# Turning the diagonal blocks of a triangular system on VectorE instead of on TensorE and ScalarE

**Profile.** One profiled execution on the slowest core, in us unless ns is written; L12 is line 12 of the kernel. 1 busy time (PEld: TensorE's weight loads), 2 busy tenths in 40 slices (PEclk: granted clock), 3 DMA queues, 4 the chain that ended last, 5 costly groups with the idle time before them and its releaser, 6 DMA issues. The chain is left out here.

```text
span 3314.7 us, 76183 instructions
## 1 busy us (share of the span) xinstructions
PE 2469.0 (74%) x32343; PEld 1667.2 (50%) x32383; DVE 1874.3 (57%) x3465; ACT 1550.5 (47%) x2673; POOL 1128.1 (34%) x1387
## 2 busy tenths in 40 slices
PE   3688775779567877577947787758895778875888
PEld 2466664226356666423635666642363566664235
DVE  4666654735557664474455766457346466645734
ACT  3555542652445553265245465336425445533642
POOL 2455554100246464400024555440003455544000
PEclk9798887879669787788967888878796689887879
DMA  1000000010000000001000000000100000000010
GB/s 53 2 2 2 2 3 1 1 44 1 14 2 2 3 2 3 1 1 44 1 14 2 2 2 2 3 1 1 44 6 9 2 2 2 2 2 1 1 43 7
DMA packets 34671, 27.33 MB, mean 8 GB/s; under 512 B 4990, under 2 KB 33670, under 8 KB 34310
## 3 DMA queue, kind: packets, MB, share of 16 engines
q1 hardware_dynamic: 34310, 22.23, 2.5%
HBM read 20.13 MB, written 2.10 MB: 7 GB/s over the span
## 5 line engine op out<-in xcount | busy, mean ns | idle before, releaser
L977 DVE SCALAR_TENSOR_TENSOR conv_acc<-conv_in,taps,conv_acc 128x512 f32<-128x512 f32 x576 | 552.5, 959 | 276.9 <-ACT conv_acc L790 262.9
L1569 DVE TENSOR_REDUCE row_max<-max_ps 128x2 f32<-128x1024 f32 x256 | 299.7, 1219 | 84.5 <-PE max_ps L1411 83.6
L1553 ACT ACTIVATE probs<-sT_ps 128x512 f32<-128x512 f32 x512 | 266.3, 612 | 79.7 <-PE sT_ps L1443 79.7
L509 PE MATMUL conv_ps<-hT,w_kqv 128*128 128x259 f32 x768 | 261.4, 472 | 11.3 <-ACT conv_in L784 8.7
L526 PE MATMUL work_ps<-ident,conv_in 128*128 128x128 f32 x768 | 143.5, 318 | 141.9 <-ACT conv_in L805 115.8
L1156 POOL TENSOR_TENSOR kq_ss<-kq_ss,minus_half 128x16 f32<-128x16 f32 x48 | 144.5, 3010 | 251.1 <-DVE kq_ss L988 250.6
L1443 PE MATMUL sT_ps<-q_T,k_T 64*128 64x512 bf16 x512 | 178.7, 444 | 52.6 <-ACT probs L1553 40.6
L805 ACT ACTIVATE conv_in<-conv_acc 128x512 f32<-128x512 f32 x192 | 120.7, 628 | 206.4 <-DVE conv_acc L977 205.8
L1743 ACT ACTIVATE gate_silu<-gate_ps 128x512 f32<-128x512 f32 x144 | 85.6, 597 | 264.9 <-PE up_ps L1710 264.4
L1659 POOL TENSOR_TENSOR st_c<-st_c,minus_half 128x4 f32<-128x4 f32 x8 | 9.5, 1192 | 551.2 <-DVE st_c L1677 551.2
L526 PEld LDWEIGHTS work_ps<-ident,conv_in 128*128 128x128 f32 x768 | 100.2, 161 | 184.8 <-ACT conv_in L805 144.7
(11 more groups left out here) (315 smaller groups left out, 5610.9 us busy)
## 6 DMA issues: line engine op xcount, KB each, us to landing
gate_up_w<-in_L_ffn_e_gate SPq DMA_DIRECT2D x4, 1024.0 KB, 5.5
gate_up_w<-in_L_ffn_e_up SPq DMA_DIRECT2D x4, 1024.0 KB, 7.9
down_w<-in_L_ffn_e_down SPq DMA_DIRECT2D x8, 512.0 KB, 8.7
x<-in_L_attn_hidden_states SPq DMA_DIRECT2D x8, 256.0 KB, 4.4
out<-h_ffn SPq DMA_DIRECT2D x16, 128.0 KB, 2.5
w_kqv<-in_L_attn_Wv SPq DMA_DIRECT2D x1, 768.0 KB
wg<-in_L_attn_Wg SPq DMA_DIRECT2D x1, 768.0 KB
wo<-in_L_attn_Wo SPq DMA_DIRECT2D x1, 768.0 KB
```

The source lines that it names most:

```text
L509: m = pe.matmul(cv[:, s, 0:PAD + N], t.w[:, w * 128:(w + 1) * 128], t.hT[:, s, start:start + PAD + N], start=True, stop=True)
L977: ve.scalar_tensor_tensor(out=ac[:, b % 2, :, :], in0=pre[:, b % 2, :, j:j + N], scalar=t.taps[:, w, j:j + 1], in1=ac[:, b % 2, :, :], op0 ...
L1553: a.activation(pt[:, M % PR, e, :], sc[n % RING][:, :], ACT.Exp).then_inc(exp_ok, 1)
L1569: v.tensor_reduce(mx[:, s, q, h:h + 2], mb[u % 2][:, :, :], AX, ALU.max).then_inc(max_ok, 1)
```

**Old kernel.**

| what | before |
|---|---|
| time, median of 3 (us) | 3295.23 |
| time of the profiled execution (us) | 3316.27 |
| its span (us) | 3314.7 |
| TensorE products, busy (us, share) | 2469.0 (74%) |
| VectorE | 1874.3 (57%) |
| ScalarE | 1550.5 (47%) |
| GpSimd | 1128.1 (34%) |
| window 272 to 340 us of the delta net: TensorE, VectorE, ScalarE, GpSimd busy (us) | 56.95, 43.25, 41.45, 35.49 |
| the products of `select`, number | 4096 (2048 instructions of the program) |

**Task.**

```python
h = _layernorm(x) * (1 + ca) + sa
# _gated_delta_net(h, ...):
q = silu(causal_conv(h @ Wq)); k = silu(causal_conv(h @ Wk)); v = silu(causal_conv(h @ Wv))
gk = -exp(A_log) * softplus(h @ Wgk + dt_bias); beta = sigmoid(h @ Wb + b_b)
q = l2norm(q) * DK ** -0.5; k = l2norm(k)
def step(S, (qt, kt, vt, bt, gt)):            # a scan over the positions
    S = S * exp(gt)
    delta = (vt - einsum('bhk,bhkv->bhv', kt, S)) * bt
    S = S + einsum('bhk,bhv->bhkv', kt, delta)
    return S, einsum('bhk,bhkv->bhv', qt, S)
x = x + ga * (rmsnorm(o) * g_norm_weight * silu(h @ Wg)) @ Wo
x = x + gb * _ffn(layernorm(x) * (1 + cb) + sb)   # attention and experts
```

**Patch.**

`select`, its ScalarE copy and its place in the ring of PSUM banks are gone. VectorE turns one 32x32 block of each system per quarter of the partitions: four block transpositions of 32 partitions x 1024 elements per unit. They read `aa` with a stride of 64 elements and write `a32`, of which `a16` is now a view of the two 16x16 diagonal blocks. `a32` lies over parts of `tnT`, `tt32`, `tn32` and `xs`, hence the waits on `y2_ps` and `diag_act`. The marks get one value per unit, but all four are equal and rounded from those before, except that `sel_mm` and `sel_out` give way to `pick` (10.318). The new loop over `ring` keeps jobs of a kind in order, so that `first_merge_T` (15.114) now comes ahead of `first_merge_N` (14.974, raised to 15.115).

```diff
-    a16, t16 = (inv[:, at:at + 512].rearrange("p (i b j) -> p i b j", i=BASE, b=2) for at in (0, 512))
+    t16 = inv[:, 512:1024].rearrange("p (i b j) -> p i b j", i=BASE, b=2)
+    a32 = inv[:, 1152:2176].rearrange("p (i j) -> p i j", i=32)
+    a16 = inv[:, 1152:2208].rearrange("p (b z) -> p b z", b=2)[:, :, 0:512].rearrange("p b (i j) -> p i b j", i=BASE)[:, :, :, 0:BASE]
...
-        ring += [(B + M["sel_mm"], "sel", u, 0), (B + M["x1_mm"], "x1", u, 0)]
+        ring += [(B + M["x1_mm"][u], "x1", u, 0)]
...
+    latest = {}
+    for k, (mark, kind, u, n) in enumerate(ring):
+        latest[kind] = max(mark, latest.get(kind, mark - 1) + 0.001)
+        ring[k] = (latest[kind], kind, u, n)
     ring.sort()
...
-            def select(u):
-                o = bank("sel", u, 0)
-                pe.wait_ge(kk_used, 6 * (u + 1))
-                if u == 0:
-                    pe.wait_ge(fixed, 1)
-                emptied(pe, "sel", u, 0)
-                for i in range(BASE):
-                    for b in range(2):
-                        for q in range(4):
-                            m = pe.matmul(o[quarter[q], (2 * i + b) * BASE:(2 * i + b + 1) * BASE],
-                                          aa[quarter[q], :, 32 * (q % 2) + BASE * b + i],
-                                          t.ident[quarter[q], 32 * q + BASE * b:32 * q + BASE * (b + 1)], start=True, stop=True)
-                m.then_inc(sel_ps, 1)
...
             def inverses():     # ScalarE
                 for u in range(UNITS4):
-                    yield P * u + M["sel_out"]
-                    a.wait_ge(sel_ps, u + 1)
-                    if u:
-                        a.wait_ge(y2_ps, 2 * u)
-                    a.activation(a16[:, :, :, :].rearrange("p i b j -> p (i b j)"), bank("sel", u, 0)[:, :],
-                                 ACT.Copy).then_inc(a16_ok, 1)
...
             def inverses():     # VectorE
                 for u in range(UNITS4):
+                    yield P * u + M["pick"][u]
+                    ve.wait_ge(kk_used, 6 * (u + 1))
+                    if u:
+                        ve.wait_ge(y2_ps, 2 * u)
+                        ve.wait_ge(diag_act, 2 * u)
+                    else:
+                        ve.wait_ge(fixed, 1)
+                    for q in range(4):
+                        ve.transpose(a32[quarter[q], :, :].rearrange("p i j -> p (i j)"),
+                                     aa[quarter[q], :, 32 * (q % 2):32 * (q % 2) + 32].rearrange("p k i -> p i k")).then_inc(a16_ok, 1)
...
-                            g_.wait_ge(a16_ok, u + 1)
+                            g_.wait_ge(a16_ok, 4 * (u + 1))
```

More of the change, by code:

```diff
@@ L315 @@
 M = dict(
[L316 to L325, removed]
@@ L326 @@
-    fixtures=-0.265, seg_in=3.289, decays=4.546, decay_step=-12.54, key_pow=3.357, key_ends=4.832, unit=7.601,
-    substitute=10.232, sub_step=0.189, expand=5.019, o_square=1.881, o_norm=1.983, tail=0.819)
+    z_mm=(-8.1469, -8.1469, -8.1469, -8.1469), stat_mm=(0.061, 0.061, 0.061, 0.061),
+    conv_mm=(-0.119, -0.119, -0.119, -0.119), tok_mm=(1.7178, 1.7178, 1.7178, 1.7178),
+    v_mm=(1.6953, 1.6953, 1.6953, 1.6953), seg_mm=(3.7968, 3.7968, 3.7968, 3.7968),
+    seg_step=(0.211, 0.211, 0.211, 0.211), key0_mm=(4.0478, 4.0478, 4.0478, 4.0478),
@@ new lines @@
+    key1_mm=(4.4441, 4.4441, 4.4441, 4.4441), key2_mm=(5.6874, 5.6874, 5.6874, 5.6874),
+    kk0_mm=(5.0151, 5.0151, 5.0151, 5.0151), kk1_mm=(5.1514, 5.1514, 5.1514, 5.1514),
+    x1_mm=(14.7828, 14.7828, 14.7828, 14.7828), y10_mm=(15.1142, 15.1142, 15.1142, 15.1142),
+    y11_mm=(14.9736, 14.9736, 14.9736, 14.9736), x20_mm=(15.3112, 15.3112, 15.3112, 15.3112),
+    x21_mm=(15.3656, 15.3656, 15.3656, 15.3656), y20_mm=(15.9932, 15.9932, 15.9932, 15.9932),
+    y21_mm=(16.0727, 16.0727, 16.0727, 16.0727), turn0_mm=(2.8814, 2.8814, 2.8814, 2.8814),
@@ new lines @@
+    turn1_mm=(2.9166, 2.9166, 2.9166, 2.9166), out_mm=(3.3322, 3.3322, 3.3322, 3.3322),
+    gate_mm=(-0.7209, -0.7209, -0.7209, -0.7209), state_mm=(-0.1367, -0.1367, -0.1367, -0.1367),
+    solve_mm=(0.3521, 0.3521, 0.3521, 0.3521), update_mm=(0.7651, 0.7651, 0.7651, 0.7651),
+    z_act=(-8.0908, -8.0908, -8.0908, -8.0908), stat_act=(-7.3906, -7.3906, -7.3906, -7.3906),
+    conv_in=(0.3284, 0.3284, 0.3284, 0.3284), conv_init=(-1.7033, -1.7033, -1.7033, -1.7033),
+    conv_silu=(1.032, 1.032, 1.032, 1.032), tok_out=(1.8925, 1.8925, 1.8925, 1.8925),
@@ new lines @@
+    v_out=(1.7244, 1.7244, 1.7244, 1.7244), squares=(-0.3688, -0.3688, -0.3688, -0.3688),
+    seg_exp=(4.0987, 4.0987, 4.0987, 4.0987), key0_out=(4.423, 4.423, 4.423, 4.423),
+    key1_out=(4.8643, 4.8643, 4.8643, 4.8643), key2_out=(5.8065, 5.8065, 5.8065, 5.8065),
+    x1_out=(14.4095, 14.4095, 14.4095, 14.4095), diagonal=(15.7327, 15.7327, 15.7327, 15.7327),
+    x20_out=(15.7084, 15.7084, 15.7084, 15.7084), x21_out=(10.3951, 10.3951, 10.3951, 10.3951),
+    y20_out=(16.2809, 16.2809, 16.2809, 16.2809), y21_out=(16.4635, 16.4635, 16.4635, 16.4635),
@@ new lines @@
+    gate_silu=(-0.4838, -0.4838, -0.4838, -0.4838), u_out=(0.5487, 0.5487, 0.5487, 0.5487),
+    o_out=(1.1068, 1.1068, 1.1068, 1.1068), turn0_out=(3.2267, 3.2267, 3.2267, 3.2267),
+    turn1_out=(-3.4163, -3.4163, -3.4163, -3.4163), z_vec=(0.0266, 0.0266, 0.0266, 0.0266),
+    l_vec=(-3.5105, -3.5105, -3.5105, -3.5105), stat_vec=(-0.9815, -0.9815, -0.9815, -0.9815),
+    taps=(0.7156, 0.7156, 0.7156, 0.7156), norms=(3.4652, 3.4652, 3.4652, 3.4652),
+    normalise=(3.9649, 3.9649, 3.9649, 3.9649), kk0_out=(5.6922, 5.6922, 5.6922, 5.6922),
@@ new lines @@
+    kk1_out=(-2.1323, -2.1323, -2.1323, -2.1323), flip=(13.2709, 13.2709, 13.2709, 13.2709),
+    y1_out=(15.4458, 15.4458, 15.4458, 15.4458), residual=(-0.2006, -0.2006, -0.2006, -0.2006),
+    new_state=(1.5618, 1.5618, 1.5618, 1.5618), variance=(2.4085, 2.4085, 2.4085, 2.4085),
+    gated=(-1.1568, -1.1568, -1.1568, -1.1568), projected=(3.7756, 3.7756, 3.7756, 3.7756),
+    fixtures=(-0.2654, -0.2654, -0.2654, -0.2654), seg_in=(3.2893, 3.2893, 3.2893, 3.2893),
+    decays=(4.5455, 4.5455, 4.5455, 4.5455), decay_step=(-12.5397, -12.5397, -12.5397, -12.5397),
@@ L328 @@
+    key_pow=(3.3572, 3.3572, 3.3572, 3.3572), key_ends=(4.8319, 4.8319, 4.8319, 4.8319),
+    unit=(7.6011, 7.6011, 7.6011, 7.6011), substitute=(10.2318, 10.2318, 10.2318, 10.2318),
+    sub_step=(0.1892, 0.1892, 0.1892, 0.1892), expand=(5.0185, 5.0185, 5.0185, 5.0185),
+    o_square=(1.8805, 1.8805, 1.8805, 1.8805), o_norm=(1.9833, 1.9833, 1.9833, 1.9833), tail=(0, 0, 0, 0.8189),
+    pick=(10.3181, 10.3181, 10.3181, 10.3181))
 HU = 6
@@ L415, in after @@
     def after(g):
-        return when(g) + (M["tail"] if g >= CHUNKS - HALF else 0.0)
+        return when(g) + M["tail"][g // HALF]
     ring = []
@@ L420, in delta_net @@
         B = P * u
-        ring += [(B + b + M["tok_mm"], "tok", u, b) for b in range(6)]
-        ring += [(B + b + M["v_mm"], "v", u, b) for b in range(6, 12)]
+        ring += [(B + b + M["tok_mm"][u], "tok", u, b) for b in range(6)]
+        ring += [(B + b + M["v_mm"][u], "v", u, b) for b in range(6, 12)]
         for n in range(3):
-            ring += [(B + M["seg_mm"] + M["seg_step"] * n, "seg", u, n)]
-            ring += [(B + 2 * n + M[f"key{k}_mm"], "key", u, 3 * n + k) for k in range(3)]
-            ring += [(B + 2 * n + M[f"kk{r}_mm"], "kk", u, 2 * n + r) for r in range(2)]
-        ring += [(B + M["sel_mm"], "sel", u, 0), (B + M["x1_mm"], "x1", u, 0)]
-        ring += [(B + M[f"y1{m}_mm"], "y1", u, m) for m in range(2)]
-        ring += [(B + M[f"x2{m}_mm"], "x2", u, m) for m in range(2)]
-        ring += [(B + M[f"y2{m}_mm"], "y2", u, m) for m in range(2)]
-    for g in range(CHUNKS):
-        ring += [(after(g) + M[f"turn{j}_mm"], "turn", g, j) for j in range(2)]
-        ring += [(after(g) + M["out_mm"], "out", g, 0)]
+            ring += [(B + M["seg_mm"][u] + M["seg_step"][u] * n, "seg", u, n)]
+            ring += [(B + 2 * n + M[f"key{k}_mm"][u], "key", u, 3 * n + k) for k in range(3)]
+            ring += [(B + 2 * n + M[f"kk{r}_mm"][u], "kk", u, 2 * n + r) for r in range(2)]
+        ring += [(B + M["x1_mm"][u], "x1", u, 0)]
+        ring += [(B + M[f"y1{m}_mm"][u], "y1", u, m) for m in range(2)]
+        ring += [(B + M[f"x2{m}_mm"][u], "x2", u, m) for m in range(2)]
+        ring += [(B + M[f"y2{m}_mm"][u], "y2", u, m) for m in range(2)]
+    for g in range(CHUNKS):
+        ring += [(after(g) + M[f"turn{j}_mm"][g // HALF], "turn", g, j) for j in range(2)]
+        ring += [(after(g) + M["out_mm"][g // HALF], "out", g, 0)]
+    latest = {}
+    for k, (mark, kind, u, n) in enumerate(ring):
+        latest[kind] = max(mark, latest.get(kind, mark - 1) + 0.001)
+        ring[k] = (latest[kind], kind, u, n)
     ring.sort()
@@ L487, in gates @@
             def gates():
-                yield M["z_mm"]
+                yield M["z_mm"][0]
                 for c in range(TILES):
@@ L491, in gates @@
                 m.then_inc(z_ps, 1)
```

(69 more changed lines are left out.)

32 lines of the change are left out of this document (15 added, 17 removed).

**Estimate beforehand.** The prediction took hand-overs among four engines, none full, to bound the delta net. Gains of 0.3 us from VectorE's hole and 1.5 us from its later wait made 1.8 us per unit, times 16 29 us: 3266 us, range 3225 to 3305.

**Effect.** Change in run time: +1.1%.

The changed kernel takes 3335.88 us (median of 4 runs, 3329.8 to 3343.92), the kernel before beside it 3298.82 us. The ratio is 1.0113 with a 95% interval of 1.0074 to 1.0152: the change costs about 37 us. The profiled execution took 3329.8 us with a span of 3328.2 us, 13.5 us above the span before. The profile before is of an execution (3316.27 us) that is slower than any of its timed ones, and this one is of the fastest, and so the stretches are compared one by one. From the start of the first tap to the end of the last addition into `x` of each turn, the delta net takes 489.1, 493.1, 487.2 and 492.9 us before, and 501.5, 499.5, 496.6 and 497.8 us after. The sum goes from 1962.2 to 1995.3 us, 33.2 us more, or 2.1 us for each of the 16 units.

The account below looks back on a forecast made before the run.

Parts of the forecast that it names:

- VectorE's idle time: While TensorE does the select in each delta net unit, VectorE idles 6.7 to 7.2 us; filling it gains 0.3 us per unit.
- The 5.5 us that the prediction called work of TensorE: The select's removed TensorE work, about 5.5 us per unit, said to lie on the path with a 0.60 us copy, 16 times.
- The length of a transposition: Each new VectorE transposition takes 1.3 to 1.9 us, four 5.2 to 7.6 us per unit, against holes of 6.7 to 7.2.
- GpSimd's substitution gets its input at about the same time as now.: In each delta net unit, the turned blocks reach GpSimd's substitution about when they did before; no delay was counted.
- The later wait: VectorE's wait for the scan's products, 2.85 us in the third unit, shrinks by 1.5 us per unit; missing in first units.
- The order of the merges: Swapping the two first merges in the ring of PSUM banks changes nothing, since their reader waits for both.
- The way to the other side: Transpositions of 2.1 us or more hold VectorE some 1.5 us over its hole per unit: 24 us, 3319 us; chance 0.12.

**Why the prediction was wrong.**

The prediction was 3266 us, in a range of 3225 to 3305 us, with a chance of 0.60 for faster by over 0.5%; the kernel took 3335.88 us, where the kernel before takes 3298.82 us, and is 1.1% slower. The main cause is that the turned blocks reach GpSimd later. Its substitution starts 12.29 us after VectorE's last product for the systems of a unit instead of 10.11 us, the mean of 16 units: 2.18 us later. GpSimd then works with only short pauses, and VectorE flips the substituted blocks 0.03 us behind its last step. The stretch from the first step to the flip became 0.5 us shorter (20.67 to 20.15 us) and that from the flip to the next unit's systems stayed at 78.5 us, so that 16 times (2.18 - 0.52), or 27 us, of the late start remained. Another 7 us stand behind the last flip of the four turns; what they come from is open. Together that is the growth of the delta nets, 33 us. A second cause may be the new order of the two first merges, which costs 14 us in the kernel before; that it costs anything in the changed kernel is not shown, as taking it out there gained 4.8 us, within the noise.

- *VectorE's idle time.* The prediction said that while TensorE works at the select, ScalarE stands idle for 4.7 to 5.0 us and VectorE for 6.7 to 7.2 us, and that transpositions put there cost VectorE next to nothing. That was right. The kernel before with the four transpositions added, and the select kept, took 3302.8 us, a ratio of 1.0007 (0.9992 to 1.0023). The 5.5 us that the prediction called work of TensorE are 4.0 us of products with a pause of 1.5 us among them, in the first unit.
- *The length of a transposition.* It said 1.3 to 1.9 us; measured was 1.94 us, so four take 7.7 us and not 5.2 to 7.6 us. The transposition that it went by, of half the elements and also strided, took 1.00 us, and twice that is 2.0 us: the upper edge had no row behind it. This term decides the sign: with transpositions of 1.23 us, reading adjacent elements, the changed kernel took 3289.4 us, 0.3% faster than before (ratio 0.9971, 0.9952 to 0.999).
- *"GpSimd's substitution gets its input at about the same time as now."* This is the step that failed: it put GpSimd's delay at nothing, without a reason, and measured were 2.18 us per unit. The length of the transpositions was held against the time until VectorE's next taps (120.94 us in the first unit), but GpSimd began before them, at 119.80 us. From the first product of the select (113.51 us) to the end of its copy (119.66 us) it was 6.15 us, while the transpositions, which start about as early (114.01 us), take 7.7 us; GpSimd waits for all of them. With nothing but a small operation ahead of the substitution in the kernel before, which delayed its first step by 1.45 us, the kernel took 3334.2 us, a ratio of 1.0105 (1.0072 to 1.0139), and its delta nets grew by 18 us.
- *The later wait.* It said that VectorE's wait for the new state would shrink by 1.5 us per unit. It shrank by more, from 119.8 to 80.0 us over the kernel, 2.5 us per unit, but no time came of it: VectorE's waits for GpSimd grew by 76 us (for the square of the scan's output from 38.4 to 102.3, for the substituted blocks from 48.5 to 60.5). With the square moved forward in GpSimd's order these two waits became 41.7 and 110.5 us, and nothing was gained, at 3342.7 us: the wait goes where the order puts it. The sum also has a slip: the 1.5 us are taken 16 times, though the prediction says itself that the first unit of a turn lacks them; 12 times would have made 3272 us.
- *The order of the merges.* It said that this changes nothing, since their reader waits for both. In the kernel before, the new order alone took 3313.0 us, a ratio of 1.0041 (1.002 to 1.0063).
- *The way to the other side.* It said that a slower kernel needs transpositions of 2.1 us or more, because VectorE would be held beyond its idle time. The kernel was slower at 1.94 us, and through GpSimd's late start: with VectorE held just as long but GpSimd fed as early as before, it took 3302.8 us. So the loss of 24 us that it named for this way points to the right side with the wrong mechanism.

Open: what the 7 us behind the last flips come from, where the order of the merges spends its time, and whether it costs anything in the changed kernel (with the old order it took 3331.1 us, a ratio of 1.0091, 1.0064 to 1.0117). The kernel with only GpSimd delayed lost 36 us for 23 us of delay; part of that lies in stretches that no edit touched, which took 8 us more in the profiled execution, at a lower granted clock, and the remainder is open.

**What to carry to other kernels.**

When work moves from one engine to another, compare the time at which its result reaches each reader, not the busy times of the two engines: here 6.15 us of products and copy became 7.7 us of transpositions, and the late start of the reader, GpSimd, cost the time, not the occupation of VectorE, which took the work over. A wait that shrinks on one engine pays only if no other wait of the same cycle grows; add up the waits of that engine over the whole stretch and see where they went. A side edit in the same change, such as a swapped pair of jobs, wants a run of its own. And a stretch that no edit touched should be timed too: here it varied by 30 us between executions, nearly the size of the effect.

**What the runs showed of the hardware.**

A block transposition on VectorE of 32 partitions x 1024 float32 elements took 1234 ns when it read adjacent elements and 1939 ns when it read with a stride of 64 elements (256 bytes), 57% more. On 128 partitions and 512 elements the kernel before has 711 ns for its plain and 1018 ns for its strided one, 43% more. The Trainium skill says in "SBUF — State Buffer", section "Door 1: The DMA port swizzle (why `[64,N]` ≈ `[32,N]`)", that consecutive accesses within one line of 16 bytes go at full bandwidth and that each access to a new line pays a penalty, which lets float32 stride over 4 elements at no cost. The trace agrees: a stride of 64 elements is far over 4, and the transposition took 57% longer; no run here shows at which stride the cost begins. It also says in "Vector Engine (DVE) Microarchitecture Reference", section 3.8, that the transposition is pipelined to sustain one element per cycle per lane. No run here shows the length of a cycle. From 512 elements (128 partitions) to 1024 (32 partitions) the time grew by 523 ns without a stride, 1.02 ns per element, and by 921 ns with one (of 32 and of 64 elements), 1.80 ns per element; that both grow with the elements and not with the partitions fits a rate per lane.

A power of 6 elements per partition on GpSimd took 1.32 us where its base was a constant one and 1.95 us where it was the variance of the output, at the same shape; whether the value of the base makes the difference is not shown.

The first product of the substitution on GpSimd, 128 x 30 float32, took 0.29 us in the kernel before with VectorE idle, 0.29 us with VectorE's transpositions beside it, and 0.78 us in the changed kernel, where VectorE's taps run beside it (means of 16 units). With the one operation ahead of it in the kernel before, which puts it beside the taps too, it took 0.63 us. The cause is not shown. It didn't lengthen the whole stretch up to the flip, which became 0.5 us shorter.
